# Two blocks of an attention kernel merged into one program, with the first chunk's queries moved among the end of the preparation

## The edit

The two blocks become one program. `prepare` no longer opens a block: it returns one function for each engine, and `attend_and_feed` calls them at the head of its own. The meeting of all engines goes, and semaphore waits stand for it (the transposes copied before the scores, all folded weights before the last four banks of half 1, the last low part before `weigh`). The loads of the first queries and keys move two steps earlier, and their split into high and low parts goes into the last step. The first two banks of queries come ahead of the last fold and the last transposes. The first four banks of half 1 come ahead of the scores of half 0. On VectorE the rotations of groups 0 and 1 of half 1 come ahead of the softmax's first part, and those of groups 2 and 3 ahead of the sums. Tiles are declared in another order, so that those of the second part that are written early lie on ones of the first that are no longer read. The loops over the other chunks are as they were.

```diff
--- before.py
+++ after.py
@@ -53,7 +53,7 @@
         eng.wait_ge(sem, count)
 
 
-def prepare(nc, t, w, scratch):
+def prepare(nc, t, w, scratch, sem):
...
-        def _(sp):
+        def prepare_sp(sp):
             def group(g, gp):
                 wait_for(sp, folded, 2 * (g - 1))
                 wait_for(sp, rope_done, g - 1)
@@ -179,6 +178,19 @@
                     store(i - 2, j % 2)
                 if j % 2 == 0 and not (isinstance(n, int) and i >= NS - 2):
                     group(2 * n + j // 2 + 1, (j // 2 + 1) % 2)
+                if isinstance(n, int) and i == NS - 3:
+                    sp.wait_ge(z_stored[0], 64)
+                    sp.dma_start(w["q_in"][:, 0, :], scratch["q_t0"][:, first]).then_inc(w["q_loaded"], 16)
+                    for half in range(2):
+                        sp.dma_start(w["q_in"][64 * half:64 * half + 64, 1, :], scratch["q_t1"][:, first])\
+                            .then_inc(w["q_loaded"], 16)
+                if isinstance(n, int) and i == NS - 2:
+                    sp.dma_start(w["keys"][:, 0, :], scratch["k_t"][:, first]).then_inc(w["keys_loaded"], 16)
+                    sp.dma_start(w["keys"][64:128, 1, :], scratch["k_t"][0:64, first]).then_inc(w["keys_loaded"], 16)
+                    sp.dma_start(w["keys"][0:64, 1, :], scratch["k_t"][64:128, first]).then_inc(w["keys_loaded"], 16)
+                    sp.dma_start(w["tab"][:, :, :, :], t["rope_features"]).then_inc(w["rope_tab_in"], 16)
+
+            first = slice(0, CT)
...
             run(sp, step)
-            for parity in range(2):
-                sp.wait_ge(z_stored[parity], 64 * (NS // 2 - 1))
-            first = slice(0, CT)
-            sp.dma_start(w["q_in"][:, 0, :], scratch["q_t0"][:, first]).then_inc(w["q_loaded"], 16)
-            for half in range(2):
-                sp.dma_start(w["q_in"][64 * half:64 * half + 64, 1, :], scratch["q_t1"][:, first])\
-                    .then_inc(w["q_loaded"], 16)
-            sp.dma_start(w["keys"][:, 0, :], scratch["k_t"][:, first]).then_inc(w["keys_loaded"], 16)
-            sp.dma_start(w["keys"][64:128, 1, :], scratch["k_t"][0:64, first]).then_inc(w["keys_loaded"], 16)
-            sp.dma_start(w["keys"][0:64, 1, :], scratch["k_t"][64:128, first]).then_inc(w["keys_loaded"], 16)
-            sp.dma_start(w["tab"][:, :, :, :], t["rope_features"]).then_inc(w["rope_tab_in"], 16)
             store(NS - 2, 0)
             store(NS - 1, 1)
 
-        @block.gpsimd
-        def _(pool):
+        def prepare_pool(pool):
             for i in range(2):
                 nc.gpsimd.memset(mix[i][:, :, :], 0.0).then_inc(mix_zero, 1)
...
-        @block.tensor
-        def _(pe):
+        def prepare_pe(pe, opening):
...
             run(pe, step)
+            opening()
             fold(NS // STEPS, 0)
             turn_tokens(NS - 1, 1)
 
-        @block.scalar
-        def _(act):
+        def prepare_act(act, opening):
             act.dma_start(wa_raw[:, :, :], t["wa_rows"]).then_inc(wa_in, 16)
...
                 if not (isinstance(n, int) and i == NS - 1):
                     split_y(n + (j + 1) // STEPS, (j + 1) % STEPS)
+                else:
+                    act.wait_ge(w["q_loaded"], 48)
+                    act.wait_ge(projected, 2 * NS - 2)
+                    for m in range(2):
+                        nc.scalar.activation(w["q_split"][:, 2 * m, :], w["q_in"][:, m, :], ACT.Copy)\
+                            .then_inc(w["q_hi_done"], 1)
                 if j % 2 == 1:
                     rope_high(2 * n + j // 2, j // 2, n)
                 copy_raw(i, j)
@@ -372,16 +377,12 @@
             run(act, step)
             norms(NS - 1, 1)
             copy_turned(NS - 2, 0, NS // 2 - 1)
-            act.wait_ge(w["q_loaded"], 48)
-            act.wait_ge(projected, 2 * NS - 2)
-            for j in range(2):
-                nc.scalar.activation(w["q_split"][:, 2 * j, :], w["q_in"][:, j, :], ACT.Copy).then_inc(w["q_hi_done"], 1)
+            opening()
             split_out(NS - 1)
+            copy_turned(NS - 1, 1, NS // 2 - 1)
             split_fold(NH // 4 - 1)
-            copy_turned(NS - 1, 1, NS // 2 - 1)
-
-        @block.vector
-        def _(dve):
+
...
+        def prepare_dve(dve, opening):
...
                 if not (isinstance(n, int) and i == NS - 1):
                     split_y(n + (j + 1) // STEPS, (j + 1) % STEPS)
+                else:
+                    for m in range(2):
+                        dve.wait_ge(w["q_hi_done"], m + 1)
+                        lo(w["q_split"][:, 2 * m + 1, :], w["q_in"][:, m, :], w["q_split"][:, 2 * m, :])\
+                            .then_inc(w["q_lo_done"], 1)
...
             run(dve, step)
-            rope_lo(NH // 4 - 1, (NH // 4 - 1) % 2)
             key_parts(NS - 1, 1)
             invert(NS - 1)
             scale(NS - 1, 1, NS // 2 - 1)
-            for j in range(2):
-                dve.wait_ge(w["q_hi_done"], j + 1)
-                lo(w["q_split"][:, 2 * j + 1, :], w["q_in"][:, j, :], w["q_split"][:, 2 * j, :])\
-                    .then_inc(w["q_lo_done"], 1)
+            dve.wait_ge(w["rope_tab_in"], 16)
+            opening(0)
+            rope_lo(NH // 4 - 1, (NH // 4 - 1) % 2)
             out_low(NS - 1)
+            opening(1)
             fold_lo(NH // 4 - 1)
+
+    prepared = {"turned": (zt_copied, NS), "out": (out_lo, NS), "rope": (rope_done, NH // 4), "nope": (nope_done, NH // 4)}
+    return prepare_sp, prepare_pool, prepare_pe, prepare_act, prepare_dve, prepared
...
+        prepare_sp, prepare_pool, prepare_pe, prepare_act, prepare_dve, prepared = prepare(nc, t, w, scratch, sem)
         q_in, q_split, keys, tab = w["q_in"], w["q_split"], w["keys"], w["tab"]
...
-            for stored in w["z_stored"]:
-                sp.wait_ge(stored, 64 * (NT // 4))
...
+            prepare_sp(sp)
             place(0, 0, True)
+            for stored in w["z_stored"]:
+                sp.wait_ge(stored, 64 * (NT // 4))
             load_latents(0, True)
             load_queries(1)
             place(0, 1, False)
...
-            def queries(c, hf, first):
+            def queries(c, hf, first, banks=range(8)):
 
                 u = 2 * c + hf
-                if hf == 0:
+                if hf == 0 and banks[0] == 0:
                     pe.wait_ge(q_hi_done, 2 * c + 2)
                     pe.wait_ge(q_lo_done, 2 * c + 2)
-                for k in range(8):
+                for k in banks:
                     g = k // 2
                     if k < 4:
-                        if k == 0 and not first:
+                        if first and hf == 1 and k % 2 == 0:
+                            pe.wait_ge(rope_scaled, 3 + g)
+                        elif first and hf == 1:
+                            pe.wait_ge(nope_copied, 3 + g)
+                        elif k == 0 and not first:
                             pe.wait_ge(c_lo_done, 2 * (u - 1))
                     elif k % 2 == 0:
                         pe.wait_ge(rope_scaled, 4 * u + g - 1)
...
-            queries(0, 0, True)
+            def first_queries():
+                pe.wait_ge(prepared["rope"][0], 4)
+                pe.wait_ge(prepared["nope"][0], 4)
+                queries(0, 0, True, range(2))
+
+            prepare_pe(pe, first_queries)
+            queries(0, 0, True, range(2, 8))
+            queries(0, 1, True, range(4))
+            pe.wait_ge(*prepared["turned"])
             scores(0, 0, True)
-            queries(0, 1, True)
+            pe.wait_ge(*prepared["rope"])
+            pe.wait_ge(*prepared["nope"])
+            queries(0, 1, True, range(4, 8))
+            pe.wait_ge(*prepared["out"])
             weigh(0, 0, False)
             scores(0, 1, False)
             output(0, 0, 0, every, True)
...
-            def nope(c, hf, first):
+            def nope(c, hf, first, groups=range(4)):
                 u = 2 * c + hf
-                if not first:
+                if not first and groups[0] == 0:
                     act.wait_ge(scored, u)
-                for g in range(4):
+                for g in groups:
                     act.wait_ge(q_bank, 8 * u + 2 * g + 2)
...
-            nope(0, 0, True)
+            prepare_act(act, lambda: nope(0, 0, True, range(1)))
+            nope(0, 0, True, range(1, 4))
             place_last(0, 0)
+            nope(0, 1, False, range(2))
             exps(0, 0)
-            nope(0, 1, False)
+            nope(0, 1, False, range(2, 4))
             place_last(0, 1)
             split_q(1)
             weighed_hi(0, 0, True)
...
+            prepare_pool(pool)
             add(0, 0, True)
...
-            dve.wait_ge(tab_in, 16)
...
-            rope(0, 0, range(4), True)
+            prepare_dve(dve, lambda g: rope(0, 0, (g,), True))
+            rope(0, 0, (2, 3), True)
+            rope(0, 1, (0, 1), False)
             shift(0, 0)
-            rope(0, 1, (0, 1), False)
+            rope(0, 1, (2, 3), False)
             sums(0, 0)
```

(40 more changed lines are left out.)

## The program it belongs to

```python
W = weights[condition]; h = einsum('bct,bcd->bdt', x, W)
q_c = rmsnorm(h @ w_qa, g_qa);  q = (q_c @ w_qb)            # 32 heads x (128 nope + 64 rope)
kv = h @ w_kva;  k_c = rmsnorm(kv[..., :64], g_kva);  k_rope = kv[..., 64:]
k_nope, v = split(k_c @ w_kvb)
q_rope, k_rope = rope(q_rope), rope(k_rope)
attn = softmax(concat(q_nope, q_rope) @ concat(k_nope, k_rope).T * 192 ** -0.5)
x = x + (attn @ v) @ w_o
```

## The kernel as it stood

| | before |
|---|---|
| median of 3 runs | 1098.75 us (1097.53 to 1098.91) |
| profiled execution, its own time | 1097.5 us |
| its span | 1095.7 us |
| TensorE busy | 1055.9 us (96%) |
| VectorE busy | 700.2 us (64%) |
| ScalarE busy | 416.8 us (38%) |
| GpSimd busy | 240.9 us (22%) |
| mean DMA rate | 113 GB/s |

### One profiled run, no edit

The page is one execution under the profiler, slowest core; times in us unless marked ns, Lnnn a source line. Parts: engine busy times, 40 slices in busy tenths (PEclk is TensorE's granted clock), DMA queues, the critical chain, the costliest instruction groups (busy, mean ns, idle before and its releaser), DMA issues.

```text
span 1095.7 us, 23703 instructions
## 1 busy us (share of the span) xinstructions
PE 1055.9 (96%) x7808; PEld 875.3 (80%) x7808; DVE 700.2 (64%) x1122; ACT 416.8 (38%) x745; POOL 240.9 (22%) x382
## 2 busy tenths in 40 slices
PE   6999878999999999999999999999999999999998
PEld 5888676878888888878888888888888777778877
DVE  4666557675677767567676756767675675545554
ACT  5666533332332333233233323333333324333442
POOL 3334122131111222111122211112221223112220
PEclk9999988999999999999999999999999999999999
DMA  7777323222323313232321323233132335366564
GB/s 298 264 272 272 114 53 88 60 82 68 99 58 90 86 50 96 70 97 57 89 86 50 96 72 96 56 89 86 50 98 74 90 89 145 130 177 175 176 177 145
DMA packets 79437, 123.84 MB, mean 113 GB/s; under 512 B 23835, under 2 KB 38946, under 8 KB 77222
## 3 DMA queue, kind: packets, MB, share of 16 engines
q1 hardware_dynamic: 62038, 94.63, 28.7%
q10 hardware_dynamic: 17360, 28.72, 9.3%
HBM read 64.57 MB, written 25.17 MB: 82 GB/s over the span
## 4 chain that ended last, share of the span: by engine, by line
PE 62%; SPq 7%; DVE 5%; issue 4%; POOL 4%; DMA 3%; ACT 1%; ACTq 1%; POOLq 0%; DVEq 0%
PE o_ps L1098 9%; PE o_ps L1099 8%; PE o_ps L1102 8%; SPq L930 6%; PE s_ps L1067 5%; POOL rot L1314 4%; PE bank L1047 4%; PE bank L1051 4%; PE bank L1048 4%; PE bank L1050 4%; PE bank L1049 4%; PE s_ps L582 3%; PE s_ps L583 2%; PE s_ps L584 2%; DMA heads<-rot 2%
## 5 line engine op out<-in xcount | busy, mean ns | idle before, releaser
L1314 POOL TENSOR_TENSOR rot<-rot_a,rot_b 128x512 f32<-128x512 f32 x96 | 151.7, 1580 | 600.1 <-DVE rot_b L1373 600.1
L1098 PE MATMUL o_ps<-n_hi,c_hi 128*128 128x512 f32 x512 | 206.5, 403 | 0.2 <-ACT c_hi L1254 0.2
L1099 PE MATMUL o_ps<-n_lo,c_hi 128*128 128x512 f32 x512 | 202.5, 395 | 0.0
L1417 DVE TENSOR_TENSOR c_lo<-bank,c_hi 128x1024 fp32r<-128x1024 f32 x64 | 78.4, 1225 | 157.2 <-ACT c_hi L1254 157.2
L1047 PE MATMUL bank<-q_split,w_hi 128*128 128x256 f32 x512 | 146.5, 286 | 6.0 <-PEq L64 3.5
L1048 PE MATMUL bank<-q_split,w_lo 128*128 128x256 f32 x512 | 146.0, 285 | 0.0
L1050 PE MATMUL bank<-q_split,w 128*128 128x256 f32 x512 | 145.9, 285 | 0.0
L1049 PE MATMUL bank<-q_split,w_hi 128*128 128x256 f32 x512 | 145.9, 285 | 0.0
L1051 PE MATMUL bank<-q_split,w 128*128 128x256 f32 x512 | 145.9, 285 | 0.0
L1102 PE MATMUL o_ps<-n_hi,c_lo 128*128 128x512 f32 x512 | 134.1, 394 | 0.0
L1228 ACT ACTIVATE heads<-bank 64x512 f32<-64x512 f32 x128 | 75.7, 591 | 142.6 <-PE bank L1051 141.4
(11 more groups left out here) (158 smaller groups left out, 1790.1 us busy)
## 6 DMA issues: line engine op xcount, KB each, us to landing
heads<-rot SPq DMA_DIRECT2D x352, 64.0 KB, 2.0
heads<-rot ACTq DMA_DIRECT2D x160, 64.0 KB, 2.1
x_in<-in_x_cols SPq DMA_DIRECT2D x16, 512.0 KB, 6.5
up<-in_up_rows SPq DMA_DIRECT2D x8, 1024.0 KB, 4.8
wo<-in_wo_rows SPq DMA_DIRECT2D x8, 1024.0 KB, 7.7
x_res<-in_x SPq DMA_DIRECT2D x16, 512.0 KB, 4.3
s_x<-x_out SPq DMA_DIRECT2D x16, 512.0 KB, 3.1
out<-heads ACTq DMA_DIRECT2D x32, 256.0 KB, 3.7
```

The source lines that it names most:

```text
L1098: pe.matmul(o_ps[:, tl, :], c_hi[:, j, toks], w["n_hi"][:, n, :], start=(n == 0), stop=False)
L1099: pe.matmul(o_ps[:, tl, :], c_hi[:, j, toks], w["n_lo"][:, n, :], start=False, stop=False)
L1314: nc.gpsimd.tensor_tensor(rot[:, :, g, :], rot_a[g % 2][:, :, :], rot_b[g % 2][:, :, :], ALU.add).then_inc(rope_added, 1)
L1417: nc.vector.tensor_tensor(view(c_lo), weighed[:, :, tl, :, :], view(c_hi).bitcast(F32), ALU.subtract).then_inc(c_lo_done, 1)
```

## Measured

Change in run time: -1.5%.

| | before | after |
|---|---|---|
| median | 1098.70 us (4 runs, 1097.53 to 1098.91) | 1081.28 us (4 runs, 1080.60 to 1083.77) |
| profiled execution, span | 1095.7 us | 1078.8 us |
| TensorE busy | 1055.9 us | 1044.1 us |
| mean granted clock over the span | 0.989 | 0.997 |

The ratio of after to before is 0.9847 (95% interval 0.9833 to 0.9862): 17.4 us faster. The forecast was 1088.0 us with a range of 1084 to 1092, so the sign was right and the gain too small by 6.7 us.

A forecast was written before the change was run, and what follows sets the result against it. The prediction took TensorE to bound the long loop, and waits the junction and first chunk. Savings of 7.7 + 2.6 + 0.5 = 10.8 us gave a forecast of 1088.0 us, range 1084.0 to 1092.0.

The forecast's parts named there:

- That waits, not TensorE, bound the junction and the first chunk: Waits at the block boundary and in the first chunk: 3.5 us between blocks, 5.7 before first scores, 3.3 before weighing.
- First scores 7.7 us earlier: From the junction to the first scores: no meeting of engines, a filled wait and a held clock save some 7.7 us.
- The 80 query matmuls of the first half: First query matmuls, ahead of the first scores: 12.2 us before, estimated 0.107 us apart and 8.5 us at 2.4 GHz.
- the terms 3.5 + 0.8 + 3.5: Ahead of the first scores: 3.5 us block wait gone, about 0.8 us transpose wait filled, about 3.5 us from the clock.
- The chain on VectorE behind the scores 2.6 us shorter: VectorE from the end of the shift to the scaling: 4.6 us instead of 7.2, with two rotations gone and banks ready.
- The small DMAs ahead of the second scores 0.5 us further: Placement that the second scores wait for: it moves along with the earlier work, perhaps 0.5 us further.
- The first scores lose nothing to the clock: First scores on TensorE: claimed no loss to the clock, since they took 3.6 us at a granted clock of 0.50.
- That the long loop is left alone: Long loop of chunks, bound by TensorE: claimed untouched by the change, with no gain counted there.
- The stated way to the slower side: First 160 query matmuls stay at 1.2 GHz, about 0.21 us each: costs about 17 us, kernel about 1105 us; slower 0.03.

## Review

### Why the prediction was right in sign and too small in size

The kernel became 17.4 us faster (1098.70 to 1081.28 us), where 10.7 us had been forecast. The main cause is the single program: without the meeting of all engines between the blocks, and with the first queries and keys loaded two steps earlier, the first scores came 6.4 us nearer in the trace (these two were not run apart). The second is that half of the second queries moved ahead of the first scores: with that undone the kernel took 1087.6 us, 6.3 us more by the medians and 5.7 us by the traces. The third is a side effect of the new order of declarations. `c_hi` and `c_lo`, the stationary tiles of the output matmuls, begin at another offset in SBUF, and that is worth 0.3 us in each chunk of the long loop, about 4.4 us in all. With the two tiles put back to their old offset the kernel took 1086.6 us. The forecast fell short because it put two things at nothing: the low clock behind TensorE's waits outside the first queries, and the long loop.

- **That waits, not TensorE, bound the junction and the first chunk: right.** The wait of 3.5 us between the blocks is gone. The one ahead of the first scores went from 5.7 to 0.9 us because matmuls now fill it; the small DMAs that it waits for take as long as before, as forecast.
- **First scores 7.7 us earlier: nearly right, 7.1 us measured,** but with a term mis-sized. The 80 query matmuls of the first half were put at 8.5 us at the full clock, by halving the 0.213 us between two at the lower level. They follow at 0.120 us and took 9.8 us, so the clock gave back about 2.4 us where 3.5 was forecast (12.2 - 8.5 is 3.7, and the terms 3.5 + 0.8 + 3.5 make 7.8). Matmuls of 256 columns did not halve exactly when the clock doubled.
- **The chain on VectorE behind the scores 2.6 us shorter: right in size, 2.5 us, but not for the reason given.** From the subtraction of the maximum to the scaling by the sum VectorE needed 4.7 us, where 4.6 was forecast and 7.2 was before. The forecast said that it had waited there for late query banks. It had waited for them for 0.2 us; the rest of the gain is work, the four multiplications of two rotations that moved out of this stretch.
- **The small DMAs ahead of the second scores 0.5 us further: too small, 1.4 us.** The wait ahead of the second scores went altogether, partly because the weighing, at the low clock, took 0.9 us longer and covered it. The two together gave the 0.5 us, by luck.
- **"The first scores lose nothing to the clock: they took 3.6 us at 0.50": wrong.** This gave the time at the low clock and nothing to compare it with. The same 32 matmuls take 1.93 us at 1.00, and a single one 381 ns instead of 633. The trace of before had the comparison: in a chunk of the long loop, at 1.00, the 64 score matmuls were busy for 3.9 us. With filling matmuls in the three waits of the first chunk, and no other change, the kernel before took 1093.7 instead of 1098.9 us, both scores 1.93 us instead of 3.64 and the outputs behind them 5.7 us instead of 6.6. In the kernel after, the clock's share outside the first queries is 1.7 + 1.1 + 0.9 - 0.9 = 2.8 us in the profiled execution; the 0.9 us lost are the weighing's, behind a wait that grew to 5.9 us. The 1.1 us of the second scores is luck of that execution in part: in two other kernels with the same order there they took 3.4 and 3.6 us, a gain of 0.2 and of nothing.
- **That the long loop is left alone: wrong, and the larger miss.** Its instructions are the same, but `c_hi` and `c_lo` begin at another offset. A chunk took 47.8 us before and 47.5 us after. With 128 bytes put ahead of the two tiles in the kernel before and 384 behind them, so that no other tile changed its offset from a multiple of 512, a chunk took 47.5 us and the kernel 1092.7 us instead of 1098.9. With 384 bytes put ahead of them and 128 behind in the kernel after, a chunk took 47.8 us again and the kernel 1086.6 us. The change's text showed the moved declarations; the forecast treated them as free.
- **The stated way to the slower side, a clock that stays at 1.2 GHz for the first 160 query matmuls: did not come.** From the preparation through the first scores TensorE paused for less than a microsecond at a time and the granted clock was 1.00. The two banks ahead of the last transposes were not needed for it, as the forecast had it: with them put back, the pause there was 0.6 us, the clock held, the first scores started 0.7 us later, and the kernel took 1082.4 us, 1.1 us more with overlapping intervals.

Term by term, 7.7 + 2.6 + 0.5 = 10.8 us had been forecast, and those terms measured 7.1 + 2.5 + 0.5 = 10.1 us. What was missing is the clock outside the first queries (1.7 + 1.1 + 0.9 = 3.7 us with the weighing's 0.9 us already in the 0.5) and 4.4 us over the rest of the kernel. The profiled execution lost 1.3 us at its head, which is scatter at least in part: 10.1 + 3.7 + 4.4 - 1.3 = 16.9 us, the difference of the spans.

On the clock, the Trainium skill ("TensorE: Matmul & The Clock Gate", section "HAM oscillation — how this bites in real kernels") says that an idle gap between bursts of matmuls sends the array back to half rate, and advises a nest that keeps TensorE fed. By that rule the traces agree: the granted clock was 0.50 behind waits of 5.6 to 5.9 us and 1.00 behind pauses of 0.6 and 0.9 us. Behind the wait of 3.3 us in the kernel before, the weighing still ran at 0.98, and the clock was at 0.50 in the pause of 1.4 us that came next and in the second scores.

On the offset, the Trainium skill ("SBUF — State Buffer", section "Operand start alignment") asks that an operand begin at a multiple of its element size, a matter of legality. The runs agree: both offsets work. They also show that the two are not equally fast.

### What to carry to other kernels

Price a wait of TensorE with what follows it. Behind waits of 5.6 to 5.9 us the matmuls here ran at half the clock, and matmuls moved into the wait, even useless ones, gave back more than they cost. Compare a short group's time at either clock before calling it unaffected. Before saying that an engine waited in a stretch, add up its work there. When a diff moves declarations, work out the new start of each hot tile of a TensorE-bound loop: a pad of 128 bytes was worth about 0.4% here by the chunks (0.5% by the ratio).

### What the runs showed of the hardware that was not expected

- Output matmuls of 512 fp32r columns follow each other at 0.232 us when their stationary tile begins 384 bytes past a multiple of 512 in its partition, and at 0.229 us when it begins on one. Query matmuls did not change (0.120 us). Only these two offsets were run: whether the rule is 512 or 256 bytes (384 is also 128 past a multiple of 256), and why the offset matters, stays open.
- Back-to-back query matmuls of 256 columns follow at 0.213 us at the lower clock and 0.120 us at the upper, a factor of 1.8. The 32 score matmuls take 3.64 and 1.93 us, a factor of 1.9.
- Behind waits alike, the clock came back after unlike times: in the first queries of the kernel before, behind the wait of 3.5 us, the matmuls were at the lower level for 5.5 us in two profiles and for 2.7 us in a third, with the same instructions up to there.
